# Gate logits from eight more columns in the value and read products, and h + m on ScalarE

## The edit

The value product gets 16 more columns: eight of the folded weights `Wv (Wg - mean Wg)`, which the read product then carries through the softmax, and eight of `Wg` itself, for the part that `h + m` adds to the logits. The logits are put together on VectorE from these and scaled by the second norm's factor, so that `normalize_h2`, `copy_xfT`, `turn_xf` and `gate` are gone. `h + m` becomes a second ScalarE activation per tile, with the scale `1 + rstd`. Banks: `turn_x` and `turn_h` share `h_bank`, `turn_m` writes `k_bank`, the values lie in two banks with the ranks beside them. One looped pair of steps is written out.

```diff
@@ run_part1
-            loops = (GROUPS - PEELED) // 2
+            loops = (GROUPS - PEELED) // 2 - 1
@@ GpSimd
             def norm_h(g):
                 normal(norm1[..., 0], norm1[..., 1], moments1_ready, norm1_steps, rstd1_ready, g)
+                pool.tensor_tensor(up1[0:HALF, g.of(2)], norm1[0:HALF, g.of(2), :, 1], one_s[0:HALF, :], ALU.add)\
+                    .then_inc(up1_ready, 1)
@@ ScalarE
+            def add_m(g):
+                act.wait_ge(up1_ready, g.count(1, 1))
+                if g.at_least(2):
+                    act.wait_ge(h2_ready, g.count(1, -1))
+                for j in range(TILES):
+                    ins = act.activation(hm[0:HALF, g.of(2), j, :], tiles_of(h_bank)[:, j, :], ACT.Identity,
+                                         bias=norm1[0:HALF, g.of(2), j, 0:1], scale=up1[0:HALF, g.of(2), j:j + 1])
+                ins.then_inc(hm_ready, 1)
-            def normalize_h2(g):
-            def copy_xfT(g):
@@ ScalarE, step
-                if in_groups(s, 0):
-                    copy_xT(t)
                 if in_groups(s, 2):
                     copy_mT(t + -2)
...
                 if in_groups(s, 0):
                     tanh(t, 1)
-                if in_groups(s, 3):
-                    normalize_h2(t + -3)
...
                 if in_groups(s, 0):
                     tanh(t, 2)
+                if in_groups(s, -1):
+                    copy_xT(t + 1)
                 if in_groups(s, 2):
                     exps(t + -2, 1)
                     exps(t + -2, 0)
-                if in_groups(s, 3):
-                    copy_xfT(t + -3)
...
                     tanh(t, 4)
                 if in_groups(s, 1):
                     normalize_h(t + -1)
+                    add_m(t + -1)
                 if in_groups(s, 0):
                     tanh(t, 5)
@@ VectorE
-            def add_m(g):
-                dve.tensor_tensor(hm[0:HALF, g.of(2)], tiles_of(h_bank), m[0:HALF, g.of(2)], ALU.add)\
-                    .then_inc(hm_ready, 1)
+            def deviations(g):
+                dve.wait_ge(rstd1_ready, g.count(1, 1))
+                dve.reciprocal(std1[0:HALF, :], norm1[0:HALF, g.of(2), :, 1]).then_inc(std1_ready, 1)
+            def gate_of_m(g):
+                dve.wait_ge(std1_ready, g.count(1, 1))
+                dve.scalar_tensor_tensor(gate_m[0:HALF], std1[0:HALF].unsqueeze(2).to_broadcast((HALF, TILES, E)), 1.0,
+                                         values_out[:, :, DG:DV], ALU.add, ALU.mult).then_inc(gate_m_ready, 1)
@@ add_read
+                dve.tensor_tensor(rows[0:HALF, g.of(2), :, 0:D], values_out[:, :, 0:D], hm[0:HALF, g.of(2)], ALU.add)
+                dve.wait_ge(gate_m_ready, g.count(1, 1))
+                dve.tensor_tensor(gate_h2[0:HALF], values_out[:, :, D:DG], gate_m[0:HALF], ALU.add)\
                     .then_inc(h2_ready, 1)
@@ choose_logits
-                dve.wait_ge(gate_mm, g.count(1, 1))
-                dve.tensor_tensor(logits[0:HALF], gate_out, bg_s[0:HALF].unsqueeze(1).to_broadcast((HALF, TILES, E)),
+                dve.wait_ge(h2_ready, g.count(1, 1))
+                dve.wait_ge(rstd2_ready, g.count(1, 1))
+                dve.tensor_tensor(scaled[0:HALF], gate_h2[0:HALF],
+                                  rows[0:HALF, g.of(2), :, RSTD:RSTD + 1].to_broadcast((HALF, TILES, E)),
+                                  ALU.mult).then_inc(choice_steps, 1)
+                dve.wait_ge(choice_steps, g.count(6, 1))
+                dve.tensor_tensor(logits[0:HALF], scaled[0:HALF],
+                                  bg_s[0:HALF].unsqueeze(1).to_broadcast((HALF, TILES, E)),
                                   ALU.add).then_inc(choice_steps, 1)
@@ TensorE
             def turn_h(g):
-                bank_free([(mT_ready, -1), (hm_ready, -1)], g)
+                bank_free([(xT_ready, 2), (hm_ready, -1)], g)
             def turn_m(g):
-                bank_free([(hm_ready, 0), (mT_ready, -1)], g)
+                bank_free([(probs_ready[1], -1)], g)
                 pe.wait_ge(m_ready, g.count(1, 1))
                 for j in range(TILES):
-                    ins = pe.transpose(h_bank[:, j * HALF:(j + 1) * HALF], m[0:HALF, g.of(2), j, :],
+                    ins = pe.transpose(k_bank[:, j * HALF:(j + 1) * HALF], m[0:HALF, g.of(2), j, :],
             def values(g):
-                    ins = pe.matmul(tiles_of(read_bank)[:, j, :], mT[:, g.of(2), j, :], wv_s[:, :],
+                    ins = pe.matmul(values_out[:, j, 0:DV], mT[:, g.of(2), j, :], wv_x[:, :],
             def ranks(g):
-                bank_free([(xT_ready, 4), (onehot_ready, 0), (xfT_ready, 0), (base_ready, -1)], g)
+                bank_free([(h2_ready, 1)], g)
-            def turn_xf(g):
-            def gate(g):
@@ TensorE, step
-                if in_groups(s, 4):
-                    gate(t + -4)
...
-                if in_groups(s, 3):
-                    turn_xf(t + -3)
```

More of the change, by code:

```diff
@@ L81, in audio_tower @@
     READ_SCALE = float(D) ** -0.5
+    DG = D + E
+    DV = D + 2 * E
     BANKS = 3
@@ L114, in audio_tower @@
         bv_s = sb("bv_s", [128, D])
+        wv_x = sb("wv_x", [128, DV])
+        bv_x = sb("bv_x", [128, DG])
+        wv_turned = sb("wv_turned", [128, 2 * D])
+        wg_c = sb("wg_c", [128, E])
+        mean_s = sb("mean_s", [128, 128])
         wg_s = sb("wg_s", [128, E])
@@ L123, in audio_tower @@
         zero_s = sb("zero_s", [128, TILES])
+        one_s = sb("one_s", [128, TILES])
         ramp = sb("ramp", [128, E])
@@ L142, in audio_tower @@
         kT = sb("kT", [128, 2, PER, L])
-        vb = sb("vb", [128, 2, TILES, 128])
-        vs = sb("vs", [128, 2, TILES, 128])
+        up1 = sb("up1", [128, 2, TILES])
+        std1 = sb("std1", [128, TILES])
+        vb = sb("vb", [128, 2, TILES, DG])
+        vs = sb("vs", [128, 2, TILES, DG])
+        gate_m = sb("gate_m", [128, TILES, E])
+        gate_h2 = sb("gate_h2", [128, TILES, E])
+        scaled = sb("scaled", [128, TILES, E])
         neg_max = sb("neg_max", [128, 2, TILES])
@@ L201, in audio_tower @@
         q_bank = pb("q_bank")
-        read_bank = pb("read_bank")
+        read_banks = ctx.enter_context(nc.psum_tensor("read_banks", [128, TILES, 256], FP32))
         score_bank = [q_bank, k_bank]
-        gate_out = turn_bank[0:HALF, 0:TILES * E].rearrange("p (j e) -> p j e", e=E)
-        rank_out = turn_bank[0:HALF, 64:64 + (TILES + 1) * E].rearrange("p (j e) -> p j e", e=E)
+        values_out = read_banks[0:HALF]
+        fold_in = read_banks[:, 0, :]
+        fold_out = read_banks[:, 2, 0:3 * E]
+        rank_out = read_banks[0:HALF, TILES - 1, DV:DV + (TILES + 1) * E].rearrange("p (j e) -> p j e", e=E)
         table_out = [bank[0:1, 0:2 * TABLE].rearrange("p (r n) -> p r n", r=2) for bank in (conv_bank[0], q_bank)]
-        slot_banks = conv_bank + [h_bank, q_bank, k_bank, read_bank, turn_bank]
+        slot_banks = conv_bank + [h_bank, q_bank, k_bank] +  [read_banks[:, 2 * b:2 * b + 2, :].rearrange('p j c -> p (j c)') for b in range(PER)]
         def tiles_of(bank, n=TILES):
@@ L257, in audio_tower @@
         rstd2_ready = sem("rstd2_ready")
[L258 to L261, removed]
+        folded = sem("folded")
+        fold_turned = sem("fold_turned")
+        fold_mm = sem("fold_mm")
+        up1_ready = sem("up1_ready")
+        std1_ready = sem("std1_ready")
+        gate_m_ready = sem("gate_m_ready")
         choice_steps = sem("choice_steps")
@@ L291, in audio_tower @@
         WARM_UP = 12
-        CONSTS = 23
+        CONSTS = 25
         block = ctx.enter_context(nc.Block())
@@ L463, in _ @@
             pool.memset(zero_s[:, :], 0.0).then_inc(consts_made, 1)
+            pool.memset(one_s[:, :], 1.0).then_inc(consts_made, 1)
+            pool.memset(mean_s[:, :], 1.0 / D).then_inc(consts_made, 1)
             pool.memset(zero_u[:, :], 0).then_inc(consts_made, 1)
@@ L667, in scale_values, with copy_fold @@
                 ins.then_inc(vs_ready, 1)
-            def normalize_h2(g):
[L670 to L677, removed]
-            def copy_xfT(g):
[L680 to L684, removed]
             def scale_values_weights():
                 act.wait_ge(weights_in, 16 * 8)
-                act.activation(wv_s[:, :], wv_s[:, :], ACT.Copy, scale=READ_SCALE).then_inc(values_scaled, 1)
-                act.activation(bv_s[:, :], bv_s[:, :], ACT.Copy, scale=READ_SCALE).then_inc(values_scaled, 1)
+                act.activation(wv_x[:, 0:D], wv_s[:, :], ACT.Copy, scale=READ_SCALE).then_inc(values_scaled, 1)
+                act.activation(bv_x[:, 0:D], bv_s[:, :], ACT.Copy, scale=READ_SCALE).then_inc(values_scaled, 1)
+                act.activation(wv_x[:, DG:DV], wg_s[:, :], ACT.Copy).then_inc(values_scaled, 1)
+            def copy_fold():
+                act.wait_ge(fold_turned, 1)
+                act.activation(wv_turned[:, :], fold_in, ACT.Copy).then_inc(folded, 1)
             def step2(t, s):
@@ L712, in step @@
             def step(t, s):
+                if s == 0:
```

(84 more changed lines are left out.)

18 lines of the change are left out of this document (5 added, 13 removed).

## What the kernel has to compute

```python
# x: (32, 256, 128); 7 taps, so a sequence has 250 tokens after the convolution; 8 experts
patches = conv_general_dilated_patches(x^T, filter_shape=(7,), window_strides=(1,), padding=((0, 0),))
w = tanh(einsum('blc,dck->bkdl', x[:, -250:, :], weights))
h = sum_k(patches_k * w_k)

m = layernorm(h)
q, k, v = m @ Wq + bq, m @ Wk + bk, m @ Wv + bv
logits = where(mask, -inf, q @ k^T)                 # causal
probs = softmax(logits, axis=1) / sqrt(128)         # over the queries
h2 = h + (m + probs @ v)

xf = layernorm(h2)
idx = argmax(xf @ Wg + bg)                          # one of 8 experts for each token
y = relu(xf @ W1[idx] + b1[idx]) @ W2[idx] + b2[idx]
out = h2 + y
```

## The kernel as it stood

| | before |
|---|---|
| median of three runs | 386.75 us (386.64 to 390.39) |
| the profiled execution, its own time | 386.64 us |
| span of that profile | 384.6 us |
| TensorE matmul (PE) busy | 342.4 us, 89% |
| VectorE (DVE) busy | 282.2 us, 73% |
| ScalarE (ACT) busy | 264.9 us, 69% |
| GpSimd (POOL) busy | 255.7 us, 66% |
| one tanh of 128x500 on ScalarE (L612), mean | 576 ns |
| one product of a tap on VectorE (L776), mean | 670 ns |
| one tile of m on ScalarE (L620), mean | 456 ns |
| one tile of xf on ScalarE (L675), mean | 483 ns |
| first and last of the 16 additions of the read (L847) start at | 36.2 and 271.5 us |

### Its profile

One profiled execution on the slowest core, in us unless ns is written; L12 is line 12 of the kernel. 1 busy time (PEld: TensorE's weight loads), 2 busy tenths in 40 slices (PEclk: granted clock), 3 DMA queues, 4 the chain that ended last, 5 costly groups with the idle time before them and its releaser, 6 DMA issues.

```text
span 384.6 us, 8056 instructions
## 1 busy us (share of the span) xinstructions
PE 342.4 (89%) x1921; PEld 243.9 (63%) x1921; DVE 282.2 (73%) x956; ACT 264.9 (69%) x727; POOL 255.7 (66%) x380
## 2 busy tenths in 40 slices
PE   7889989999998998998999999758787999999960
PEld 5336647565574664765657657455675799999950
DVE  0878897878887797888788888863755677777740
ACT  3667859777787885887878778657553577777730
POOL 3354365785866868668578586755477777777771
PEclk9999999999999999999999999988998999999995
DMA  7910000110100101011010000024023434333210
GB/s 188 369 44 3 28 29 27 28 50 14 50 27 28 46 29 34 27 34 48 20 34 27 7 20 27 0 68 103 12 65 108 123 99 108 93 104 103 75 40 0
DMA packets 28843, 22.51 MB, mean 59 GB/s; under 512 B 4499, under 2 KB 26390, under 8 KB 28688
## 3 DMA queue, kind: packets, MB, share of 16 engines
q1 hardware_dynamic: 24528, 13.90, 13.4%
q0 software_dynamic: 4288, 8.30, 6.6%
HBM read 13.29 MB, written 9.48 MB: 59 GB/s over the span
## 4 chain that ended last, share of the span: by engine, by line
PE 38%; issue 20%; DVE 16%; POOL 15%; ACT 6%; DMA 1%; DVEq 1%; POOLq 1%; ACTq 0%
POOL routed L531 8%; PE conv_bank L1121 5%; DVE prod L776 4%; PE conv_bank L1254 4%; PE conv_bank L1230 4%; POOL norm L499 3%; ACT m L620 3%; PE q_bank L1142 3%; DVE stats L853 3%; DVE hm L814 2%; PE conv_bank L1246 2%; PE conv_bank L1241 1%; PE h_bank L1230 1%; ACT conv_bank L612 1%; PE h_bank L1254 1%
## 5 line engine op out<-in xcount | busy, mean ns | idle before, releaser
L1121 PE MATMUL conv_bank<-xT,tokw 128*128 128x500 f32 x224 | 110.7, 593 | 6.9 <-DVE prod L776 5.9
L776 DVE TENSOR_TENSOR prod<-conv_bank,xT 128x500 f32<-128x500 f32 x112 | 73.7, 670 | 15.6 <-ACT conv_bank L612 14.1
L558 POOL DMA_INDIRECT out_dram<-done_rows,tl x70 | 68.2, 974 | 21.6 <-issue 14.3
L531 POOL DMA_INDIRECT routed<-rows,row_at x64 | 63.4, 991 | 23.7 <-issue 23.7
L612 ACT ACTIVATE conv_bank<-conv_bank 128x500 f32<-128x500 f32 x112 | 64.5, 576 | 13.0 <-PE conv_bank L1121 13.0
L516 POOL TENSOR_TENSOR prod<-prod 128x500 f32<-128x500 f32 x48 | 59.8, 1245 | 10.3 <-DVE prod L776 7.2
L1121 PEld LDWEIGHTS conv_bank<-xT,tokw 128*128 128x128 f32 x224 | 36.5, 190 | 28.4 <-issue 16.3
L985 DVE TENSOR_TENSOR res<-tl,b_s 128x128 f32<-128x128 f32 x70 | 20.4, 292 | 21.3 <-PE conv_bank L1230 10.2
L703 ACT ACTIVATE xs<-tl 128x128 f32<-128x128 f32 x70 | 33.9, 484 | 0.0
L620 ACT ACTIVATE m<-h_bank,norm 125x128 f32<-125x128 f32 x64 | 24.0, 456 | 12.9 <-POOL norm L501 12.9
L675 ACT ACTIVATE xf<-rows 125x128 f32<-125x128 f32 x64 | 26.2, 483 | 0.0
(11 more groups left out here) (206 smaller groups left out, 869.8 us busy)
## 6 DMA issues: line engine op xcount, KB each, us to landing
tl<-routed SPq DMA_DIRECT2D x70, 65.5 KB, 1.9
x_in<-in_x_dram SPq DMA_DIRECT2D x16, 256.0 KB, 2.9
out_dram<-done_rows,tl POOLq DMA_INDIRECT x70, 2.3
w_s<-in_L_ffn_W_dram SPq DMA_DIRECT2D x1, 1024.0 KB, 5.8
w_s<-in_L_ffn_W_dram SPq DMA_DIRECT2D x2, 512.0 KB, 7.2
b_s<-in_L_ffn_b_dram SPq DMA_DIRECT2D x1, 1024.0 KB, 8.8
routed<-rows,row_at POOLq DMA_INDIRECT x64, 2.4
routed<-padding_rows SPq DMA_DIRECT2D x9, 65.5 KB
```

The costliest lines, as they stand in the source:

```text
L531: pool.indirect_dma_start(out=routed, out_offset=bass.IndirectOffsetOnAxis(ap=row_at[:, g.of(2), j:j + 1], axis=0), in_=rows[:, g.of(2), j ...
L558: pool.indirect_dma_start(out=out_rows, out_offset=bass.IndirectOffsetOnAxis(ap=tl[:, j.of(RING), TOKEN:ROW].bitcast(UINT32), axis=0), in_ ...
L776: dve.tensor_tensor(prod[:, g.of(2), k].rearrange("p (b t) -> p b t", b=PER), w, xT[:, g.of(2), :, k:k + L], ALU.mult).then_inc(conv_mul, 1)
L1121: pe.matmul(conv_bank[n][:, 0:GT], tokw[:, k, :], xT[:, g.of(2), :, TAPS - 1:TX], start=True, stop=True).then_inc(conv_mm, 1)
```

## Measured

The edit cost 4.7% of the run time.

The changed kernel takes 404.96 us, the median of four runs (404.22 to 405.55), against 386.69 us for the kernel before beside it. The ratio is 1.047, with a 95% interval of 1.041 to 1.053. The change makes the kernel 18 us slower. Ratios here are of undisturbed runs alone, while the medians take in every run, also one disturbed run of the kernel with `h + m` put back on VectorE and one of the kernel before beside it. From here on, a number that begins with L is a line of the kernel whose profile is shown.

The account below looks back on a forecast made before the run. The prediction took a ring of waits through all engines, not PE's work, to bound the steady step. It summed 386.75 + 6 (steps) - 2.5 (drain) + 0.5 (fold) to about 390.5 us, range 378 to 397.

Parts of the forecast that it names:

- the steady steps: 14 steps between additions of the read: each about 0.4 us longer, some 6 us in all.
- What sets the step: Steady steps: a ring through all engines sets the step; PE's removed work, about 1.3 us per step, should mostly become idle.
- h + m on ScalarE: Between m and the sixth tanh: four new tiles, 1.5 us; first convolution product 2.85 us after m, where it was 2.36.
- The start: First groups: only the fold of the weights was counted, costing about 0.5 us.
- The drain: Last groups: they lose normalising, turn and gate of xf, giving 2 to 3 us back.
- The other side: Steady steps: m starts earlier, PE's work sets the step, 0.6 to 0.8 us won each, about 375 us; faster by over 1%: 0.28.

## Afterwards

### Why the prediction was wrong

The direction was right and the size was not: 390.5 us with a range up to 397 was forecast, and 405 was measured. The forecast added 6 us for the steady steps and 0.5 for making the folded weights, and took 2.5 back in the drain of the last groups.

**What sets the step: right.** The forecast said that the steady step is set by a ring through all engines (places, scatter, norm, m, sixth tanh, sixth tap, first convolution product, queries, first tanh, first tap, places) and that TensorE's removed products become idle time. In the changed kernel the chain of waits goes through just this ring, and TensorE was busy 175.6 of 200 us from 50 us on where it had been busy 187.6. With h + m on VectorE again and the gate's products still gone, four steps without a clock dip took 15.66 us each, against 15.69 before. So removing those products was worth nothing in these steps.

**h + m on ScalarE: right in kind, too large in its own size, and with a term missing.** It was put at about 0.4 us per step, since it stands ahead of the sixth tanh. In the step where the first convolution product waits for the sixth tap it started 2.64 us after m, and not 2.85 (before: 2.36). In the other step the copy of the turned m started 0.3 us later and that of the queries 0.2 us later (3.64 us after m, where it was 3.48), and not 0.4. Whole steps without a dip took 0.3 us more on average. The missing term is TensorE's clock: the wait ahead of that product grew from 0.94 to 1.94 us, and behind three of the six waits in this place from 50 to 250 us the granted clock fell. In the 3.6 us from 165.0 us its mean was 0.56, and queries and keys took 3.58 us in place of 2.08. The three steps with a dip took 3.3 us more than their like. With 0.3 us for each of 14 steps, about 4 us, that is most of the 8.1 us that these steps lost; the rest is not placed. So the forecast 6 us was near the 8.1 measured by luck, through two errors of opposite sign. The Trainium skill, in "TensorE: Matmul & The Clock Gate", section "What's actually happening", has the lower clock as the resting state, which activity lifts. The trace agrees: the clock falls behind a stretch with a gap in it, here of 1.94 us. With h + m moved behind the bias of the keys the kernel took 401.3 us, its waits in this place were at most 1.46 us, and no dip was left from 50 to 250 us at even less TensorE work. So the dips go with the longer wait and not with the smaller total. But h + m on ScalarE makes only 0.3 us of that wait's growth: with h + m back on VectorE it was still 1.66 us in most steps, one dip was left, and three with the start mended as well.

**The start: the step that failed.** Only 0.5 us for the fold stood there. Measured were 11.8 us until the first addition of the read, more than all else together. Two things in the diff, both in the order of the streams, had not been followed through the first groups. The turn of x now stands ahead of the scores and the first turn of h, and for the third group it waits 4.28 us for a load that landed at 20.7 us, behind the expert weights: with that load issued ahead of the weights alone, the first addition of the read came 4.3 us earlier and the kernel took 400.6 us. And the products that fold the weights (the fold) wait 2.3 us for a copy behind h + m on ScalarE, ahead of the turn of m: with them moved behind the scores alone it took 402.7 us. Alone these two moves bring the first addition forward by 4.3 and 1.5 us. Together they bring more, and TensorE's clock is the likely reason: its mean was 0.80 from 16 to 50 us (before: 1.00), and it is full again when both waits go. With h + m on VectorE the kernel took 399.2 us and its first addition came at 47.5 us; with the load and the fold moved as well it took 390.6 us, with the first addition at 38.0 us and a clock of 1.00 from 16 to 50 us.

**The drain: failed.** 2 to 3 us were to come back, since the last groups no longer normalise, turn and multiply for the gate. From the last addition of the read to the start of the last scatter both kernels take 26.5 us (271.5 to 298.0 before, 290.6 to 317.1 after), and 113.1 us to the end. The last group's places did come earlier, 19.3 us behind the addition in place of 19.9, but GpSimd took them up no earlier, 22.7 us behind it against 22.6. In both kernels its stream was still writing out finished rows of part 2. First the kernel before, then after:

```profile
291.40 0.35 DVE L919 CAST row_at<-row_sum 125x4 uint32<-125x4 f32 x1
...
294.11 0.99 POOL L531 DMA_INDIRECT routed<-rows,row_at  x1 [0.54 <-issue]
```

```profile
309.85 0.17 DVE L958 CAST row_at<-row_sum 125x4 uint32<-125x4 f32 x1
...
311.25 0.97 POOL L576 DMA_INDIRECT out_dram<-done_rows,tl  x1 [0.30 <-issue]
...
313.27 0.99 POOL L549 DMA_INDIRECT routed<-rows,row_at  x1 [0.54 <-issue]
```

**The other side** (an earlier m lets TensorE's own work set the step, 375 us) did not happen in any run.

**The main cause.** The 18 us are mostly the new order of the streams: the turn of x that waits for a late load, with the fold ahead of the turn of m, which make the late start, and h + m on ScalarE ahead of the sixth tanh, which lengthens the steps. Clock dips come on top of both. With h + m back on VectorE the ratio to the kernel before fell from 1.047 to 1.024, and with the load and the fold moved as well to 1.009; in microseconds that is 6 to 9 us for each of the two, by medians or by ratios (405.0, 399.2 and 390.6 us). In the traces the two moves bring the first addition of the read forward by 9.5 us (47.5 to 38.0), and h + m on VectorE shortens 14 steps by 6.4 us (16.20 to 15.75 each); two dips fewer in that profile are part of these 6.4. Some 3 us are left, 0.9%. The profile shows 1.8 us of them in the start and 1.5 net in the steps, which have three dips. The waits there of 1.6 us or more (before: 0.94) come with the turn of m, which starts 0.06 us after m in place of 0.77, since it no longer waits for h + m and TensorE has less work ahead of it. Which of these two makes the dips, and what would remove them, was not tried.

### What to carry to other kernels

In a pipeline of engines that wait for each other in a ring, busy time says little: TensorE was the busiest engine, and its busy time in 200 us of steady steps fell by 6% without a shorter step, while 1.5 us of new work on ScalarE, at a point of the ring, cost. Before moving an instruction in an in-order stream, follow it through the first turns as well as the steady ones: there its data may still be behind a large load, and everything behind it waits too. And less work on TensorE can be a longer wait ahead of its next product, and a dip of its clock: a forecast should have a term for products at the lower level behind a wait that grows.

### What the runs showed of the hardware that was not expected

The granted clock fell behind single short waits: 1.94 us in one step and 1.66 us in another, behind shorter gaps of up to 0.74 us in the same step. Waits of the same 1.94 and 1.66 us at other times left the clock full. Between 50 and 250 us it fell behind three of six waits of 1.46 to 2.04 us in the changed kernel, and behind four of twelve of 1.60 to 1.93 us in the two kernels with h + m on VectorE again. Before, six waits of 0.93 or 0.94 us in the same place brought none. A dip makes queries and keys 1.5 us longer, and the step 0.6 to 1.6 us.

Landing took 7.7 us for 256 KB of x asked for behind the expert weights, where the median of the 16 loads of x is 2.9 us. It was 7.3 us in the kernel before too, where nothing waited for it. The Trainium skill, in "DMA: Bandwidth & Descriptors", section "Queues, rings and completion order", says that each DMA engine takes the descriptors of a ring in their order, which fits: all these loads are SyncE's, and moving the one ahead of the weights took the wait away.
